# A graph layer's edge placement and gathers: shared overflow blocks, scans ahead of the moments, and a mask copied into pairs of columns

## The chip, the cores and the metric

The kernel runs on one core of a Trainium2 chip. The metric is the device time of one execution in microseconds. The engines are TensorE (PE; PEld is its weight load), VectorE (DVE), ScalarE (ACT), GpSimd (POOL) and SyncE (SP, which only issues DMAs here).

## The reference, cut to what matters

```python
xn = layernorm(x)                                   # x: 3125 x 256
gathered = edge_weight[:, None] * xn[dst]           # 50000 edges
support  = segment_sum(gathered, src, 3125)
x = x + relu(support @ w_gnn) + linear_attention(xn) # 8 heads, one batch of 3125
x = x + ffn(layernorm(x))                            # 8 experts, top 2, 256 -> 512 -> 256
```

The edges come sorted by dst. The change touches the graph layer alone.

## The kernel before, in words

**Placement of the edges (the front).** The nodes are 25 tiles (NT) of 125 (T). The 50000 edges lie in 391 columns of 128 partitions (J), which are 17 windows (NW) of 23 columns (COLS). DVE computes each edge's tile, a mask for each tile (`mask`, 128 x 25 x 392 in bf16) and running counts inside each window (`seen`, 25 scans). Then comes a loop over the 17 windows. For window w, PE makes the ranks of the edges with all-ones matmuls in two halves (`prefix`), DVE reduces these (`rank_f`, `spot_f`, `key`), makes a one-hot over lanes (`hot_lane`) and, for each of six fields of an edge (row in the tile, two parts of the table row, three bf16 parts of the weight), the product of mask and field (`fields`: columns a pair at a time, then tiles, then the two columns of the pair). PE's 31 matmuls (`place`) put every edge at its lane and its slot; ScalarE copies the result to `places`. A window and tile have one slot of 128 edges; what overflows goes to an 18th slot of the tile (C = NW + 1 = 18 slots, NB = 450 blocks). Should even that be too small, a slow branch adds the rest (`over_*`); it is not taken with these inputs.

Beside this loop, PE turns the normalised x tile by tile (`xturn`), multiplies by w_gnn (`gee`), and the result goes to a table in DRAM from which rows are gathered. ScalarE normalises x and makes the two copies of each tile. The order in which every engine walks through all this is one list made by `front()`: each item has a time (only an order, no microseconds) and each engine takes its own items in list order. `prefix` of window w stands at 10w and 10w + 2, `hot` and `field` at 10w + 4, `place` at 10w + 15, `xturn` of tile t at -30 + 4.5t and `gee` 3 behind it.

**The stages behind it.** A second list, made by `stages()`, orders the rest. For each of the 450 blocks GpSimd gathers 128 rows of the table by `slot_col` into a ring of RING = 12 buffers (`rows`); before a gather it waits until the block 12 earlier was multiplied (`block_added`). DVE makes one-hots of the rows (`onehot`, six blocks at a time), PE sums a tile over its 18 blocks. Between the blocks lie the projections for q, k, v (`qkv`), attention, routing of pairs of tiles to the experts (GpSimd: `send`), the experts' matmuls and the scatter that adds their result to the output (GpSimd: `give`). GpSimd, too, takes gathers, sends and gives in list order. Gathers begin when DVE has set `slots_set`.

Lines of the kernel before that the prediction's steps touch: L1056 to L1063 moments of x, L1084 scans, L1111 to L1120 reductions and keys, L1126 one-hot over lanes, L1135 products, L732 normalisation, L742 and L748 copies of a turn and a gee, L840 to L846 prefix matmuls, L869 turn, L879 gee, L856 and L859 place, L690 gathers, L699 sends, L709 gives, L899 sums of blocks.

Of the kernel before, what the change touches and what calls it, by code (L numbers as in the profile page):

```python
# [22 lines left out]
P = 128  # L23
# [9 lines left out]
LATE = 12  # L33
SPILL = 8
LN_SPLIT = 5
WAIT_PAIRS = 3
BIG = 65536.0
FIELDS = 6
C = NW + 1
NB = NT * C  # L40
HEADS, HD = 8, 32
NE, HID = 8, 512
# [5 lines left out]
PART = 6  # L48
RING = 12
ROOM = 26 * P  # L50
# [42 lines left out]


def update_of(k):

    return next(p for p in range(PAIRS) if k < full_slots(p))


def front():  # L100


    at = []
    for w in range(NW):
        at.append((10 * w, 1, "prefix", w, 0))
        at.append((10 * w + 2, 1, "prefix", w, 1))
        at.append((10 * w + 4, 2, "hot", w, 0))
        at.append((10 * w + 4, 3, "field", w, 0))
        at.append((10 * w + 15, 4, "place", w, 0))
    for t in range(NT):  # L110
        at.append((-30 + 4.5 * t, 5, "xturn", t, 0))
        at.append((-27 + 4.5 * t, 6, "gee", t, 0))
    return [(name, i, j) for _, _, name, i, j in sorted(at)]
# [71 lines left out]
def apart(eng, passed):  # L185


    eng.sem_inc(passed, 1)
# [27 lines left out]
def build(nc, x, src, dst, edge_weight, w_gnn, wq, bq, wk, bk, wv, bv, wo, bo, gamma, beta, Wr, br,  # L216
          W1, b1, W2, b2, out):
    ctx = ExitStack()
    with ctx:
# [35 lines left out]
        slot_w = sb("slot_w", [P, NT, C])  # L255
        slot_col = sb("slot_col", [P, NT, C], I32)


# [19 lines left out]
        key = sb("key", [P, NW, COLS + SPILL], BF16, early)  # L278
        over_w = sb("over_w", [P, J], F32, early)
        col_now = sb("col_now", [P, 1], I32, early)  # L280
        row_now = sb("row_now", [P, 1], F32, early)

        with ExitStack() as placing:
# [6 lines left out]
            bias_in = sb("bias_in", [P // 4 + NE, BIAS], F32, placing)  # L290
            zeros = sb("zeros", [P, 800], F32, placing)
            src_i = sb("src_i", [P, J], I32, placing)
            tile_i = sb("tile_i", [P, J], I32, placing)
            tile_f = sb("tile_f", [P, J], F32, placing)
            rest = sb("rest", [P, J], F32, placing)
            tile_b = sb("tile_b", [P, J], BF16, placing)
# [3 lines left out]
            big_b = sb("big_b", [P, P], BF16, placing)  # L300
            below = sb("below", [P, P], F32, placing)
            below_b = sb("below_b", [P, P], BF16, placing)
            first_not = sb("first_not", [P, J], BF16, placing)
            mask = sb("mask", [P, NT, J + 1], BF16, placing)
            seen = sb("seen", [P, NT, J], BF16, placing)
            spilled = sb("spilled", [P, NW, NT], F32, placing)
            spill_at = sb("spill_at", [P, NW, NT], F32, placing)
            spill_b = sb("spill_b", [P, NW, NT], BF16, placing)
            rank_f = sb("rank_f", [P, COLS], F32, placing)
# [4 lines left out]
            places = sb("places", [P, C, FIELDS, NT], BF16, placing)  # L314
            flag = sb("flag", [P, NW, COLS + SPILL], F32, placing)
            count = sb("count", [P, 3], F32, placing)
# [10 lines left out]

        rows = sb("rows", [P, RING, D])
        onehot = sb("onehot", [P, 2, PART, T])
        x_keep = sb("x_keep", [P, 3, D])  # L330
# [49 lines left out]
        many = sb("many", [P, NE])  # L380
        end_at = sb("end_at", [1, NE], I32)
        fill = rows[:, :, :].rearrange("p a n -> p (a n)")[:, 0:(NE + 1) * ROW].rearrange("p (e n) -> p e n", e=NE + 1)
# [4 lines left out]
        def prefix_p(w, half):  # L387
# [41 lines left out]
            "x_ready", "x_normed", "xn_turned", "xn_t_set", "g_mm", "g_copied"))  # L429
        g_stored = [sem(f"g_stored{i}") for i in range(2)]  # L430
        (mask_set, seen_set, spill_set, counted, prefix_mm, half_ranked, hot_set, field_set, placed, place_taken) = map(sem, (
            "mask_set", "seen_set", "spill_set", "counted", "prefix_mm", "half_ranked", "hot_set", "field_set", "placed", "place_taken"))
# [3 lines left out]
            "over_step"))  # L436
        slots_set = sem("slots_set")
        row_in = [sem(f"row_in{c}") for c in range(RING)]
# [120 lines left out]
        def _(sp):  # L559
# [17 lines left out]
            for k in range(8):  # L577
                w = N * D // T // 8
                sp.dma_start(extra.rearrange("(p a) n -> p (a n)", p=T)[:, k * w:(k + 1) * w], zeros[0:T, 0:w]).then_inc(zeros_out, 16)

# [75 lines left out]
        def _(pool):  # L656
# [27 lines left out]
            for name, p, q in plan:  # L684
                if name == "sum":
                    x_ = p
                    if x_ >= RING:
                        pool.wait_ge(block_added, x_ - RING + 1)
                        apart(pool, pool_passed)
                    pool.indirect_dma_start(rows[:, x_ % RING, :], None, table,  # L690
                                            bass.IndirectOffsetOnAxis(ap=slot_col[:, x_ // C, x_ % C:x_ % C + 1], axis=0))\
                        .then_inc(row_in[x_ % RING], 16)
                if name == "send":
# [21 lines left out]
        def _(act):  # L715
# [20 lines left out]
            for name, i, half in front_plan:  # L736
# [6 lines left out]
                if name == "gee":  # L743
                    t = i
                    act.wait_ge(g_mm, t + 1)
                    if t >= 2:
                        act.wait_ge(g_stored[t % 2], 16 * (t // 2))
                    act.activation(g_out[0:T, t % 2, :], g_p[0:T, :], ACT.Copy).then_inc(g_copied, 1)  # L748
                if name == "place":
                    w = i  # L750
                    act.wait_ge(placed, w + 1)
                    act.activation(places[:, w, :, :].rearrange("p f t -> p (f t)"), place_p[w % 2], ACT.Copy).then_inc(place_taken, 1)
                    if w == 1:
                        act.wait_ge(small_in, SMALL)
                        act.activation(bias_rows[:, :], bias_in[:, :], ACT.Copy).then_inc(bias_split, 1)
# [69 lines left out]
        def _(pe):  # L825
# [62 lines left out]
            for name, p, q in plan:  # L888
                n = tiles_of(p) if p < PAIRS else 0
                if name == "sum":  # L890
# [5 lines left out]
                    if x_ % PER_PAIR % PART == 0:  # L896
                        pe.wait_ge(onehot_set, i * parts_of(0) + part + 1)
                    pe.wait_ge(row_in[x_ % RING], 16 * (x_ // RING + 1))
                    pe.matmul(agg[t % 2][0:T, :], onehot[:, (i * parts_of(0) + part) % 2, x_ % PER_PAIR % PART, :], rows[:, x_ % RING, :],  # L899
                              start=c == 0, stop=c == C - 1).then_inc(block_added, 1)  # L900
# [127 lines left out]
        def _(dve):  # L1028
# [51 lines left out]
            s(m)  # L1080
            moments(LN_SPLIT, NT, 1)
            with nc.allow_low_precision(reason="counts up to 23 are whole numbers that bf16 holds"):
# [16 lines left out]
            dve.wait_ge(counted, 1)  # L1099
            s(dve.tensor_scalar(spilled[:, :, :], count_w.rearrange("p (w t) -> p w t", w=NW), -float(P), 0.0, ALU.add, ALU.max))  # L1100
            for w in range(1, NW):
                s(dve.tensor_tensor(spill_at[:, w, :], spill_at[:, w - 1, :], spilled[:, w - 1, :], ALU.add))
            dve.tensor_scalar(spill_b[:, :, :], spill_at[:, :, :], float(2 * P), None, ALU.min).then_inc(spill_set, 1)

            for name, i, half in front_plan:
# [15 lines left out]
                if name == "hot":  # L1121
                    w = i
                    n = COLS + SPILL
                    if w >= 2:
                        dve.wait_ge(placed, w - 1)
                    dve.tensor_tensor(hot_lane[:, w % 2, :, 0:n], lane_of[:, :, 0:n], key[:, w, 0:n].unsqueeze(1).to_broadcast([P, P, n]),  # L1126
                                      ALU.is_equal).then_inc(hot_set, 1)
                if name == "field":
                    w = i
                    lo, n = w * COLS, COLS  # L1130
                    if w >= 2:
                        dve.wait_ge(placed, w - 1)
                    n = COLS + 1
                    for f in range(FIELDS):
                        m = dve.tensor_tensor(fields[:, w % 2, f, :, :, :], mask[:, :, lo:lo + n].rearrange("p t (a u) -> p a t u", u=2),  # L1135
                                              vals[:, f, lo:lo + n].rearrange("p (a u) -> p a u", u=2).unsqueeze(2).to_broadcast([P, n // 2, NT, 2]),
                                              ALU.mult)
                    m.then_inc(field_set, 1)


            dve.wait_ge(bias_split, 1)
            dve.tensor_tensor(bias_rows[P // 4:, :], bias_in[P // 4:, :], bias_rows[P // 4:, :].bitcast(F32), ALU.subtract).then_inc(bias_split, 1)
            s(dve.tensor_scalar(flag[:, :, :], key[:, :, :], float(P), None, ALU.is_ge))
# [14 lines left out]
            dve.wait_ge(place_taken, NW + 1)  # L1158
            dve.scalar_tensor_tensor(slot_col[:, :, :], by_slot(1), float(P // 2), by_slot(2), ALU.mult, ALU.add)
            dve.tensor_copy(slot_row[:, :, :], by_slot(0))  # L1160
            s(dve.tensor_tensor(slot_w[:, :, :], by_slot(3), by_slot(4), ALU.add))
            s(dve.tensor_tensor(slot_w[:, :, :], slot_w[:, :, :], by_slot(5), ALU.add))
# [245 lines left out]
```

## Time and profile before

| | |
|---|---|
| time, median of 3 | 1140.59 us (1136.2 to 1140.68) |
| profiled execution, its own time | 1139.93 us |
| its span, granted clock | 1138.0 us, 0.837 |
| PE busy | 857.4 us (75%) |
| DVE busy | 666.4 us (59%) |
| POOL busy | 621.7 us (55%) |
| ACT busy | 235.5 us (21%) |
| first gather | 239.35 us |
| last gather | 992.98 us |

The shares are means over stages with different limits, so each stage has to be read by itself: its busy times, and the wait that ends last in it. A row of the timeline gives the start in the span, the busy time, engine, line, operation, output and inputs, the number of instructions merged, and in brackets the idle time ahead of it with what ended it. Successive instructions of one engine overlap a little.

### The profile page before, as it was taken

How to read it: one execution, taken by the hardware profiler on the slowest of the kernel's cores; microseconds unless marked ns; L12 is line 12 of the kernel's file. 1: busy time of each engine (PE TensorE's matmuls, PEld its weight loads, DVE VectorE, ACT ScalarE, POOL GpSimd, SP SyncE). 2: the span in 40 equal slices, each digit the busy share in tenths (PEclk: the TensorE clock that was granted, in tenths of full speed). 3: DMA queues.
4: the chain of work that ended last, by engine and by line, in shares of the span. 5: the costliest groups of instructions: out<-in, count | busy, mean ns of one | idle time of the engine just before them, and what ended most of it. 6: DMA issues, size and time to landing. Idle time of an engine off the chain costs nothing.

```text
span 1138.0 us, 14896 instructions
## 1 busy us (share of the span) xinstructions
PE 857.4 (75%) x4316; PEld 658.0 (58%) x4316; DVE 666.4 (59%) x1845; ACT 235.5 (21%) x550; POOL 621.7 (55%) x571
## 2 busy tenths in 40 slices
PE   1227766449998577978887788887978887878995
PEld 1115555439997355856665556565756565656774
DVE  6598999946776586565536455464545455552221
ACT  1003310004543120012212111120201121212442
POOL 0000000047777666767777777777777777741332
PEclk9658987769999767579889879697978889878998
DMA  5201121056556733444445444444444454433232
GB/s 157 71 9 33 33 78 54 1 168 194 136 133 165 268 93 97 110 125 118 128 114 131 111 132 117 125 115 124 105 109 123 117 126 114 121 74 72 47 57 33
DMA packets 81313, 120.56 MB, mean 106 GB/s; under 512 B 16593, under 2 KB 62272, under 8 KB 81236
## 3 DMA queue, kind: packets, MB, share of 16 engines
q0 software_dynamic: 36064, 72.86, 26.6%
q1 hardware_dynamic: 40164, 40.53, 11.9%
q10 hardware_dynamic: 5008, 6.22, 1.8%
q8 instruction: 39, 0.64, 0.2%
q14 instruction: 38, 0.31, 0.1%
HBM read 90.96 MB, written 28.55 MB: 105 GB/s over the span
## 4 chain that ended last, share of the span: by engine, by line
PE 38%; DVE 19%; DMA 18%; issue 12%; POOL 10%; ACT 2%; ACTq 1%; SPq 1%; POOLq 1%; DVEq 0%
PE bank L899 11%; DMA rows<-table,slot_col 7%; POOL rows L690 7%; DMA out<-y,x_blk 5%; DVE fields L1135 4%; PE bank L912 4%; DMA x_in<-in_x 3%; POOL out L709 3%; DVE hot_lane L1126 2%; PE bank L909 2%; DVE seen L1084 2%; PE bank L1000 2%; DMA x<-base 2%; PE bank L1009 1%; PE bank L1021 1%
## 5 line engine op out<-in xcount | busy, mean ns | idle before, releaser
L690 POOL DMA_INDIRECT rows<-table,slot_col x450 | 463.0, 1029 | 386.5 <-DVEq L1173 236.1
L899 PE MATMUL bank<-rows,onehot 128*125 128x256 f32 x900 | 304.2, 447 | 89.1 <-DMA rows<-table,slot_col 88.7
L899 PEld LDWEIGHTS bank<-rows,onehot 128*125 128x125 f32 x900 | 172.4, 217 | 138.8 <-DMA rows<-table,slot_col 97.0
L709 POOL DMA_INDIRECT out<-y,x_blk x56 | 91.7, 1638 | 101.3 <-DMA out<-y,x_blk 55.4
L1383 DVE TENSOR_TENSOR h_l<-bank,h_h 128x512 fp32r<-128x512 f32 x56 | 38.7, 691 | 128.7 <-ACT h_h L816 128.6
L699 POOL DMA_INDIRECT routed<-z,to_row x50 | 64.5, 1290 | 23.0 <-issue 21.5
L1188 DVE TENSOR_TENSOR onehot<-lane_row,slot_row 128x750 f32<-128x750 f32 x75 | 70.3, 937 | 8.4 <-PE bank L899 5.3
L1021 PE MATMUL bank<-w2h,h_h 128*128 x224 | 72.4, 323 | 0.0
L1190 DVE TENSOR_TENSOR onehot<-onehot,slot_w 128x750 f32<-128x750 f32 x75 | 70.6, 941 | 2.6
L1135 DVE TENSOR_TENSOR fields<-mask,vals 128x600 bf16<-128x600 bf16 x102 | 70.8, 763 | 0.0
L856 PE MATMUL bank<-fields,hot_lane 128*128 128x150 bf16 x391 | 43.7, 286 | 33.4 <-issue 33.4
L1380 DVE TENSOR_TENSOR x_l<-bank,x_h 128x256 fp32r<-128x256 f32 x56 | 23.3, 417 | 75.3 <-ACT x_h L806 75.3
L1022 PE MATMUL bank<-w2l,h_h 128*128 x224 | 66.4, 296 | 0.0
L1023 PE MATMUL bank<-w2h,h_l 128*128 x224 | 66.3, 296 | 0.0
L856 PEld LDWEIGHTS bank<-fields,hot_lane 128*128 128x128 bf16 x391 | 40.8, 150 | 35.9 <-issue 35.6
L811 ACT ACTIVATE h<-bank 128x512 f32<-128x512 f32 x56 | 33.4, 597 | 131.2 <-PE bank L1002 131.2
L821 ACT ACTIVATE y<-bank,x_blk 128x256 f32<-128x256 f32 x56 | 26.5, 474 | 152.2 <-PE bank L1023 152.2
L1000 PE MATMUL bank<-w1h,x_h 128*128 x112 | 56.0, 500 | 0.0
L879 PE MATMUL bank<-wg_s,xn_all 128*125 128x256 f32 x100 | 35.1, 484 | 20.2 <-ACT xn_all L742 20.2
L1021 PEld LDWEIGHTS bank<-w2h,h_h 128*128 128x128 f32 x224 | 45.4, 202 | 7.6 <-issue 0.9
L1001 PE MATMUL bank<-w1l,x_h 128*128 x112 | 49.4, 441 | 0.0
L1002 PE MATMUL bank<-w1h,x_l 128*128 x112 | 49.3, 441 | 0.0
(243 smaller groups left out, 1512.9 us busy)
## 6 DMA issues: line engine op xcount, KB each, us to landing
x_blk<-routed SPq DMA_DIRECT2D x56, 129.0 KB, 2.8
rows<-table,slot_col POOLq DMA_INDIRECT x450, 3.0
w2l<-in_L_ffn_W SPq DMA_DIRECT2D x8, 512.0 KB, 10.7
w1l<-in_L_ffn_W ACTq DMA_DIRECT2D x8, 512.0 KB
table<-g_out SPq DMA_DIRECT2D x25, 125.0 KB
extra<-zeros SPq DMA_DIRECT2D x8, 390.6 KB
x_keep<-in_x SPq DMA_DIRECT2D x25, 125.0 KB
extra_in<-extra SPq DMA_DIRECT2D x25, 125.0 KB
```

What stands on the lines that cost most here:

```text
L690: pool.indirect_dma_start(rows[:, x_ % RING, :], None, table, bass.IndirectOffsetOnAxis(ap=slot_col[:, x_ // C, x_ % C:x_ % C + 1], axis=0))\
L699: pool.indirect_dma_start(routed, bass.IndirectOffsetOnAxis(ap=to_row[0:T, p % 2, b, k:k + 1], axis=0), z[0:T, p % 2, b, k, :], None).then ...
L709: pool.indirect_dma_start(out, bass.IndirectOffsetOnAxis(ap=x_blk[:, k % XBUF, D + 1:ROW].bitcast(I32), axis=0), y[:, k % YBUF, :], None, ...
L856: pe.matmul(place_p[w % 2].rearrange("p (f t) -> p f t", f=FIELDS), hot_lane[:, w % 2, :, j], fields[:, w % 2, :, j // 2, :, j % 2], start ...
L899: pe.matmul(agg[t % 2][0:T, :], onehot[:, (i * parts_of(0) + part) % 2, x_ % PER_PAIR % PART, :], rows[:, x_ % RING, :], start=c == 0, sto ...
L1000: pe.matmul(h_p, x_h[:, k % 2, c, :], high, start=False, stop=False)
L1021: pe.matmul(y_p, h_h[:, c, :], high, start=False, stop=False)
L1022: pe.matmul(y_p, h_h[:, c, :], low, start=False, stop=False)
L1023: m = pe.matmul(y_p, h_l[:, c, :], high, start=False, stop=c == HC - 1)
L1135: m = dve.tensor_tensor(fields[:, w % 2, f, :, :, :], mask[:, :, lo:lo + n].rearrange("p t (a u) -> p a t u", u=2), vals[:, f, lo:lo + n]. ...
L1188: s(dve.tensor_tensor(now, iota_row[:, :].unsqueeze(1).to_broadcast([P, hi - lo, T]), row_of.unsqueeze(2).to_broadcast([P, hi - lo, T]), A ...
L1190: dve.tensor_tensor(now, now, w_of.unsqueeze(2).to_broadcast([P, hi - lo, T]), ALU.mult).then_inc(onehot_set, 1)
```

## The change

Three things. The 25 tiles share their overflow blocks in groups of SHARE = 3: the edges that overflow are put into lanes one tile behind another, so that one gather (`spill_col`, `spill_rows`) serves three tiles; each tile still multiplies its 18th block. The ring has 10 buffers for the other 17 blocks of a tile, and two for the overflow. DVE does the scans, the fields and the offsets of the overflow before the moments of tiles 5 to 24. ScalarE gets a new item `spread`: it copies the mask of one window into `mask_pair` (600 elements, in the order of `fields`), and DVE's six products read this; it stands at 10w - 14 and waits for the products of window w - 2. The turns and gees of tiles 5 to 24 move to 8 + 6.4(t - 5) and 3 behind. Some buffers are made smaller or shared.

```diff
+SHARE = 3
...
+GROUPS = -(-NT // SHARE)
...
-RING = 12
+RING = 10
...
+def sum_of(r):
+
+    return r // NW * C + r % NW
...
+        at.append((10 * w - 14, 4, "spread", w, 0))
     for t in range(NT):
-        at.append((-30 + 4.5 * t, 5, "xturn", t, 0))
-        at.append((-27 + 4.5 * t, 6, "gee", t, 0))
+        x_ = -40 + 4 * t if t < LN_SPLIT else 8 + 6.4 * (t - LN_SPLIT)
+        at.append((x_, 5, "xturn", t, 0))
+        at.append((x_ + 3, 6, "gee", t, 0))
...
-            flag = sb("flag", [P, NW, COLS + SPILL], F32, placing)
+            flag = sb("flag", [P, NW, COLS + SPILL], BF16, placing)
...
+            mask_pair = sb("mask_pair", [P, 2, (COLS + 1) // 2, NT, 2], BF16, placing)
...
-                sp.dma_start(extra.rearrange("(p a) n -> p (a n)", p=T)[:, k * w:(k + 1) * w], zeros[0:T, 0:w]).then_inc(zeros_out, 16)
+                sp.dma_start(extra.rearrange("(p a) n -> p (a n)", p=T)[:, k * w:(k + 1) * w].rearrange("p (r n) -> p r n", r=4), zeros[0:T, :].unsqueeze(1).to_broadcast([T, 4, w // 4])).then_inc(zeros_out, 16)
...
-                    x_ = p
-                    if x_ >= RING:
-                        pool.wait_ge(block_added, x_ - RING + 1)
-                        apart(pool, pool_passed)
-                    pool.indirect_dma_start(rows[:, x_ % RING, :], None, table,
-                                            bass.IndirectOffsetOnAxis(ap=slot_col[:, x_ // C, x_ % C:x_ % C + 1], axis=0))\
-                        .then_inc(row_in[x_ % RING], 16)
+                    t, c = divmod(p, C)
+                    r = t * NW + c
+                    if c < NW:
+                        if r >= RING:
+                            pool.wait_ge(block_added, sum_of(r - RING) + 1)
+                            apart(pool, pool_passed)
+                        pool.indirect_dma_start(rows[:, r % RING, :], None, table,
+                                                bass.IndirectOffsetOnAxis(ap=slot_col[:, t, c:c + 1], axis=0)).then_inc(row_in[r % RING], 16)
+                    elif t % SHARE == 0:
+                        g = t // SHARE
+                        if g >= 2:
+                            pool.wait_ge(block_added, (g - 1) * SHARE * C)
+                            apart(pool, pool_passed)
+                        pool.indirect_dma_start(spill_rows[:, g % 2, :], None, table,
+                                                bass.IndirectOffsetOnAxis(ap=spill_col[:, g:g + 1], axis=0)).then_inc(spill_in[g % 2], 16)
...
+                if name == "spread":
+                    w = i
+                    lo, n = w * COLS, COLS + 1
+                    if not w:
+                        act.wait_ge(mask_set, 1)
+                    if w >= 2:
+                        act.wait_ge(field_set, w - 1)
+                    act.activation(mask_pair[:, w % 2, :, :, :], mask[:, :, lo:lo + n].rearrange("p t (a u) -> p a t u", u=2), ACT.Copy).then_inc(spread_set, 1)
...
-                    pe.wait_ge(row_in[x_ % RING], 16 * (x_ // RING + 1))
-                    pe.matmul(agg[t % 2][0:T, :], onehot[:, (i * parts_of(0) + part) % 2, x_ % PER_PAIR % PART, :], rows[:, x_ % RING, :],
+                    if c < NW:
+                        r = t * NW + c
+                        pe.wait_ge(row_in[r % RING], 16 * (r // RING + 1))
+                        from_rows = rows[:, r % RING, :]
+                    else:
+                        g = t // SHARE
+                        pe.wait_ge(spill_in[g % 2], 16 * (g // 2 + 1))
+                        from_rows = spill_rows[:, g % 2, :]
+                    pe.matmul(agg[t % 2][0:T, :], onehot[:, (i * parts_of(0) + part) % 2, x_ % PER_PAIR % PART, :], from_rows,
...
-            moments(LN_SPLIT, NT, 1)
+            dve.sem_inc(mask_set, 1)
...
+            s(dve.tensor_reduce(spill_sum[:, :], spilled[:, :, :].rearrange("p w t -> p t w"), AX.X, ALU.add))
+            n = NT // SHARE * SHARE
+            first, sums = (a.rearrange("p (g i) -> p g i", i=SHARE) for a in (spill_at[:, 0, 0:n], spill_sum[:, 0:n]))
+            for i in range(1, SHARE):
+                s(dve.tensor_tensor(first[:, :, i], first[:, :, i - 1], sums[:, :, i - 1], ALU.add))
             for w in range(1, NW):
                 s(dve.tensor_tensor(spill_at[:, w, :], spill_at[:, w - 1, :], spilled[:, w - 1, :], ALU.add))
             dve.tensor_scalar(spill_b[:, :, :], spill_at[:, :, :], float(2 * P), None, ALU.min).then_inc(spill_set, 1)
+            moments(LN_SPLIT, NT, 1)
...
+                if name == "field" and i == 5:
+                    dve.wait_ge(bias_split, 1)
+                    dve.tensor_tensor(bias_rows[P // 4:, :], bias_in[P // 4:, :], bias_rows[P // 4:, :].bitcast(F32), ALU.subtract).then_inc(bias_split, 1)
                 if name == "field":
                     w = i
-                    lo, n = w * COLS, COLS
                     if w >= 2:
                         dve.wait_ge(placed, w - 1)
-                    n = COLS + 1
+                    dve.wait_ge(spread_set, w + 1)
+                    lo, n = w * COLS, COLS + 1
                     for f in range(FIELDS):
-                        m = dve.tensor_tensor(fields[:, w % 2, f, :, :, :], mask[:, :, lo:lo + n].rearrange("p t (a u) -> p a t u", u=2),
+                        m = dve.tensor_tensor(fields[:, w % 2, f, :, :, :], mask_pair[:, w % 2, :, :, :],
...
-            dve.wait_ge(bias_split, 1)
-            dve.tensor_tensor(bias_rows[P // 4:, :], bias_in[P // 4:, :], bias_rows[P // 4:, :].bitcast(F32), ALU.subtract).then_inc(bias_split, 1)
...
-            dve.scalar_tensor_tensor(slot_col[:, :, :], by_slot(1), float(P // 2), by_slot(2), ALU.mult, ALU.add)
+            dve.scalar_tensor_tensor(slot_col[:, :, :], by_slot(1), float(P // 2), by_slot(2), ALU.mult, ALU.add).then_inc(cols_set, 1)
             dve.tensor_copy(slot_row[:, :, :], by_slot(0))
+            n = NT // SHARE * SHARE
+            dve.wait_ge(cols_set, 1)
+            with nc.allow_low_precision(reason="row numbers under 3125 with zeros"):
+                dve.tensor_reduce(spill_col[:, 0:n // SHARE], slot_col[:, 0:n, NW].rearrange("p (g i) -> p g i", i=SHARE), AX.X, ALU.add)
+                dve.tensor_reduce(spill_col[:, n // SHARE:], slot_col[:, n:NT, NW].rearrange("p (g i) -> p g i", g=1), AX.X, ALU.add)
```

## Rows read from the trace of the kernel before

**Rows 1.** Windows: length, PE, PEld, DVE, ACT, POOL busy (instructions), granted clock, DMA share, GB/s
```profile
83.00:154.00 71.00, 54.33 (x377) 41.03 (x378) 64.75 (x106) 24.34 (x60) 0.00 (x0) 0.91 0.11 32
154.00:229.00 75.00, 41.64 (x330) 37.36 (x328) 71.53 (x117) 2.66 (x9) 0.00 (x0) 0.72 0.12 45
...
248.00:360.00 112.00, 111.43 (x651) 100.99 (x651) 73.57 (x143) 51.63 (x158) 87.60 (x81) 0.98 0.61 167
...
600.00:700.00 100.00, 82.56 (x385) 60.04 (x384) 54.80 (x182) 17.79 (x37) 78.06 (x73) 0.88 0.47 120
```

**Rows 2.** Waits from 535 to 1000: total us, times, longest
```profile
PE bank L899 <- DMA rows<-table,slot_col: 73.5, 60, 3.3
POOL rows L690 <- issue: 70.1, 230, 0.3
...
POOL rows L690 <- PE bank L899: 12.2, 40, 0.3
```

**Rows 3.** Timeline of POOL: start, busy, line, idle time ahead
```profile
505.74 1.20 POOL L699 DMA_INDIRECT routed<-z,to_row  x1 [3.79 <-issue]
...
866.07 0.94 POOL L690 DMA_INDIRECT rows<-table,slot_col  x1 [0.30 <-issue]
```

**Rows 4.** Timeline of PE: the block of tile 20 beside gather 375
```profile
865.31 1.05 PE L899 MATMUL bank<-rows,onehot 128*125 128x256 f32 x2
```

**Rows 5.** Timeline of DVE ahead of the loop
```profile
42.13 6.63 DVE L1056 BATCH_NORM_STATS2 stat<-x_in 125x6 f32<-125x256 f32 x20 [14.44 <-DMA x_in<-in_x]
...
52.93 21.67 DVE L1084 TENSOR_TENSOR_SCAN seen<-first_not,mask 128x391 bf16<-128x391 bf16 x25
...
87.37 3.66 DVE L1135 TENSOR_TENSOR fields<-mask,vals 128x600 bf16<-128x600 bf16 x6
```

**Rows 6.** Timeline of DVE in rounds 8 and 9; costliest groups, one row
```profile
157.70 3.62 DVE L1135 TENSOR_TENSOR fields<-mask,vals 128x600 bf16<-128x600 bf16 x6
...
163.33 2.29 DVE L1126 TENSOR_TENSOR hot_lane<-lane_of,key 128x3968 bf16<-128x3968 bf16 x1
165.54 4.77 DVE L1135 TENSOR_TENSOR fields<-mask,vals 128x600 bf16<-128x600 bf16 x6
...
228.47 0.95 DVE L1142 TENSOR_TENSOR bias_rows<-bias_in,bias_rows 8x768 fp32r<-8x768 f32 x1
...
L1190 DVE TENSOR_TENSOR onehot<-onehot,slot_w 128x750 f32<-128x750 f32 x75 | 70.6, 941 | 2.6
```

**Rows 7.** Timeline of ACT: two copies, of 256 and of 1024 elements
```profile
24.71 0.38 ACT L748 ACTIVATE g_out<-bank 125x256 f32<-125x256 f32 x1 [2.22 <-PE bank L879]
...
277.35 1.07 ACT L785 ACTIVATE w2h<-w2l 128x1024 fp32r<-128x1024 f32 x1
```

**Rows 8.** Timelines of ACT, PE and DVE: one chain, and two rows of an earlier one
```profile
107.91 0.59 ACT L732 ACTIVATE x_in<-x_in,rs 125x256 f32<-125x256 f32 x1
...
108.55 0.43 PE L869 MATMUL bank<-ident,x_in 125*128 125x125 f32 x2 [0.98 <-ACT x_in L732]
108.82 0.31 PE L840 MATMUL bank<-seen,ones_b 128*128 128x275 bf16 x1
...
109.29 0.44 DVE L1111 TENSOR_REDUCE rank_f<-bank 128x11 f32<-128x275 f32 x1 [0.44 <-PE bank L841]
...
109.46 1.13 PE L879 MATMUL bank<-wg_s,xn_all 128*125 128x256 f32 x4 [0.20 <-ACT xn_all L742]
110.42 0.31 PE L840 MATMUL bank<-seen,ones_b 128*128 128x300 bf16 x1
...
111.08 0.47 DVE L1111 TENSOR_REDUCE rank_f<-bank 128x12 f32<-128x300 f32 x1 [1.34 <-PE bank L846]
...
85.49 0.59 ACT L732 ACTIVATE x_in<-x_in,rs 125x256 f32<-125x256 f32 x1
...
89.14 0.44 PE L840 MATMUL bank<-seen,ones_b 128*128 128x275 bf16 x1
```

**Rows 9.** Timeline of SP: the eight zero writes
```profile
154.09 12.10 SPq L579 DMA_DIRECT2D extra<-zeros  x8
```

More of the change, by code:

```diff
@@ L256, in build @@
         slot_col = sb("slot_col", [P, NT, C], I32)
+        spill_col = sb("spill_col", [P, GROUPS], I32)
         early = ExitStack()
@@ L278, in build @@
         key = sb("key", [P, NW, COLS + SPILL], BF16, early)
-        over_w = sb("over_w", [P, J], F32, early)
         col_now = sb("col_now", [P, 1], I32, early)
@@ L290, in build @@
             bias_in = sb("bias_in", [P // 4 + NE, BIAS], F32, placing)
-            zeros = sb("zeros", [P, 800], F32, placing)
+            zeros = sb("zeros", [P, 200], F32, placing)
             src_i = sb("src_i", [P, J], I32, placing)
@@ L294, in build @@
             tile_f = sb("tile_f", [P, J], F32, placing)
+            over_w = tile_f
             rest = sb("rest", [P, J], F32, placing)
@@ L300, in build @@
             big_b = sb("big_b", [P, P], BF16, placing)
-            below = sb("below", [P, P], F32, placing)
+            below = rest[:, 0:P]
             below_b = sb("below_b", [P, P], BF16, placing)
@@ L305, in build @@
             seen = sb("seen", [P, NT, J], BF16, placing)
+            mask_pair = sb("mask_pair", [P, 2, (COLS + 1) // 2, NT, 2], BF16, placing)
             spilled = sb("spilled", [P, NW, NT], F32, placing)
             spill_at = sb("spill_at", [P, NW, NT], F32, placing)
+            spill_sum = sb("spill_sum", [P, NT], F32, placing)
             spill_b = sb("spill_b", [P, NW, NT], BF16, placing)
@@ L328, in build @@
         rows = sb("rows", [P, RING, D])
+        spill_rows = sb("spill_rows", [P, 2, D])
         onehot = sb("onehot", [P, 2, PART, T])
@@ L380, in build @@
         many = sb("many", [P, NE])
-        end_at = sb("end_at", [1, NE], I32)
+        end_at = other_rank[0:1, 0, :].bitcast(I32)
         fill = rows[:, :, :].rearrange("p a n -> p (a n)")[:, 0:(NE + 1) * ROW].rearrange("p (e n) -> p e n", e=NE + 1)
@@ L430, in build @@
         g_stored = [sem(f"g_stored{i}") for i in range(2)]
+        spread_set = sem("spread_set")
         (mask_set, seen_set, spill_set, counted, prefix_mm, half_ranked, hot_set, field_set, placed, place_taken) = map(sem, (
@@ L436, in build @@
             "over_step"))
-        slots_set = sem("slots_set")
+        slots_set, cols_set = sem("slots_set"), sem("cols_set")
+        spill_in = [sem(f"spill_in{i}") for i in range(2)]
         row_in = [sem(f"row_in{c}") for c in range(RING)]
```

## The prediction, made before the result was known

> **What bounds the kernel now.** I read the windows first, because this kernel is two programs in a row [rows 1]. Until about 229 us it places the edges: from 83 us on VectorE is busy 64.75 us of 71 and 71.53 of 75, so in this front VectorE sets the time. From 248 to 360 TensorE is busy 111.43 us of 112. In the 600 to 700 stretch, which stands for all of 507 to 993, TensorE is busy 82.56 us and GpSimd 78.06.
>
> The shares would make TensorE the bound of the last stretch too. The waits say otherwise [rows 2]: between 535 and 1000 TensorE waits 73.5 us for gathered rows, while GpSimd waits for nothing but its own 0.3 us of issue, 230 times. Its timeline shows it [rows 3]: a gather takes 0.95 us and 0.30 us of issue, so 1.25 us, one behind the other. The last idle time longer than that is the 3.79 us ahead of the send at 505.74 (which waits for routing, hence for DVE and PE); the last gather is at 992.98, and from 507 to there GpSimd has no idle time above 0.35 us. So 507 to 993 is GpSimd's queue, and what is taken out of it comes off the time. Ahead of 505.74 TensorE and the routing chain are the bound, and gathers saved there buy nothing. After 993 comes a tail of experts and adding scatters that the change does not touch; it shifts with what is ahead of it.
>
> **Shared overflow blocks.** Before, each of 25 tiles has 18 gathers, 450. After, 25 x 17 = 425 and one overflow gather for each of 9 groups, 434. Of the 16 removed, six belong to tiles up to 8, before the send at 505.74, and count for nothing. Ten (tiles 10, 11, 13, 14, 16, 17, 19, 20, 22, 23) lie in GpSimd's stretch: 10 x 1.25 = 12.5 us [rows 3]. TensorE still does all 450 blocks; it can follow, since it idles 73.5 us for rows.
>
> Against this stands the ring of 10 in place of 12. A gather now waits for the block that lies 10 ordinary blocks back. Counting gathers and blocks along the two timelines, that block is done at least 1.6 us ahead of the gather nearly everywhere after 507. The tight place is tile 20: gather 375 is issued at 866.07, and the block that it would wait for (365) is the first of those at 865.31 to 866.36 [rows 3, 4], no margin left; tiles 21 and 22 have about half a microsecond. I take 1.5 us for all of these, bounds 0 and 10 (if GpSimd stalls two ring places, 2.5 us, in each of four pairs of tiles). Around 500 two gathers come 3 us later, in the shadow of the send's 3.79 us. From 248 to 505 a smaller lead costs nothing, TensorE being the bound. This part: -12.5 + 1.5 = **-11**, bounds -12.5 and -2.
>
> **Scans ahead of the moments.** DVE stands idle 14.44 us at 42.13 for the big load of x [rows 5]. The scans (21.67 us) and what follows them up to the first reduction at about 83, 30 us in all, need only the edges. They now start where DVE falls idle, at 42.13 - 14.44 = 27.7, and the moments come at about 58, when x has long landed. That is -14.4 at the start of the loop. Added there: one reduction of 425 (0.5 us, by the 300-element one of 0.47 [rows 8]) and two small additions, 1.0 together. The first product group, which ended at 91.0 (87.37 + 3.66), would end at 77.6.
>
> **The products.** A round of the loop is 4.22 us of reductions, keys and the one-hot (161.32 to 165.54) and six products: 3.62 us in even rounds, 4.77 in odd ones, where columns start on an odd element [rows 6], so 0.61 and 0.785 each with their overlap. The one-hot beside them, also bf16 with two tensors, does 3968 elements in 2.29 us; at that rate 600 take 0.35. So the products run far below the rate of packed pairs, and what differs is the mask read as lone pairs, each in another row of it. After the change the mask is one run. What remains odd is vals: one pair read 25 times. DVE reads a repeated word at full rate in the one-hot weighting: 750 f32 elements with w_of repeated, 941 ns [rows 6], no slower than its 750 elements at one each. So I take 0.39 for even rounds. In odd ones vals still starts off a word; between 0.39 and 0.39 + 0.175 (the present difference) I take 0.47. Bounds for all: 0.35, and 0.61 to 0.785 as now.
>
> The Trainium skill's Vector Engine (DVE) Microarchitecture Reference, section 5.2, says that a port streams at full rate only while its elements come in runs of at least two adjacent 4-byte words, and charges 1.73 ns against 1.05 where a source hops every word. The mask's pairs are such hops and the row agrees (300 words by 1.73 is 0.52 us plus a fixed part, against 0.61 measured). Taken to the letter it speaks against this change: the pairs of vals are lone words too, and the products would stay at 0.61. The sum by it is the first rival.
>
> **The copies and their wait.** ScalarE's copy of 600 elements: 1024 take 1.07 us and 256 take 0.38 [rows 7], so 0.7; with hops it may be 1.0. Its 17 copies lie beside DVE's rounds, and DVE never waits for one directly, being two rounds ahead. But the copy of round w+2 waits for the products of round w, and ScalarE is in order. Behind it stand the normalisation of an x tile and the copies of its turn; behind these, in PE's order, the prefix matmuls of round w+1; and DVE needs those right after the products of round w. Before, PE did them while DVE made the one-hot. So wherever an xturn lies between 10w+6 and the prefixes of 10w+10 and 10w+12, DVE stands still. The links are in [rows 8]: normalisation (107.91) to turn 0.64; turn to prefix 0.27; prefix half 0 to reduction 0.47, half 1 0.66; normalisation over turn, copy and gee to the next prefix (110.42) 2.51, and 3.65 at the lower clock (85.49 to 89.14). With 0.77 for copy and semaphore:
> - turn ahead of half 0 (xturn at 59.2, 129.6): 0.77 + 0.64 + 0.27 + 0.47 = 2.15, twice
> - turn and gee ahead of half 0 (46.4, 116.8): 0.77 + 2.51 + 0.47 = 3.75, twice
> - turn between the halves (20.8, 40, 91.2, 110.4): 0.77 + 0.64 + 0.27 + 0.66 less the first reduction 0.44 = 1.9, four times
> - turn ahead of half 0, gee ahead of half 1 (8, 27.2, 78.4, 97.6): 0.77 + 2.51 + 0.66 - 0.44 = 3.5, four times
>
> That is 33.4 us, and about 46 with the slower links. The granted clock was 0.91 in 83 to 154 and 0.72 behind it [rows 1]; I take 39.
>
> **The front's sum.** First products end at 77.6 - 6 x 0.22 = 76.3. Sixteen rounds: 16 x 4.22 = 67.5; products 8 x 2.34 + 8 x 2.82 = 41.3; waits 39; the bias subtraction, moved into the loop, 0.85. That is 225, against 229.4 where the same work ends now (bias included, 228.47 + 0.95 [rows 6]). With 0.5 us for the two reductions to spill_col ahead of slots_set the front gives **-4**: of some 42 us gained by scans and products, the new wait takes nearly all. The zero writes move with the last gee, from 154.09 [rows 9] to about 205. They should land before 235; if not, SP's first loads and the 4 MB of w2l are late, whose first use (277.35 [rows 7]) leaves some 10 us of cover.
>
> **Sum.** -4 - 11 = -15 on the profiled execution's 1139.93, so **1125**; that execution lies 0.7 below the median of 1140.59, which changes nothing. A measurement of this kernel tells 0.5%, 5.7 us, from no change.
>
> **Rivals.**
> 1. The products stay at 0.61 in every round, the copy only aligning the odd ones. For it: vals stays a lone pair. Against it: the repeated f32 word at full rate. Front: 77.6 + 16 x (4.22 + 3.66) + 0.85 + 39 = 243.5, so +14.5; total +3.5, **1143**. Chance 0.13.
> 2. Slower: the products keep both prices (odd ones because vals still starts off a word) while the wait is added. Eight odd rounds more by 1.1 us: front +23, total +12, **1152**. It turns the sign once the products save less than 12 of the 70.8 us that they take (27 in the forecast: -15 + 27 = +12 without it), and can be measured below 6. Chance 0.09.
> 3. The ring of 10 eats the gathers: GpSimd waits for PE in each pair and the main part gives 2 to 4. **1133** to 1136. For it: 40 times a block was the last releaser of a gather already [rows 2]. Against it: each within 0.3 us. Chance 0.12.
> 4. Products at 0.35 in all rounds and the fast links: front -4 - 5 - 5.6, total -26, **1114**. Chance 0.12.
> 5. The change does not serialise: ScalarE's wait is hidden after all, and the front gives -42. **1087**. The queue orders speak against it. Chance 0.02.
>
> My forecast (1118 to 1131) has 0.49; 0.03 is left for something unseen, on the slow side.
>
> **The numbers.** Range 1112 to 1146: it holds the forecast, rivals 1 and 3 and most of 4, and leaves out 2 and 5. Faster: 0.49 + 0.12 + 0.02 + a third of rival 3, 0.67. Same: most of 1 and two thirds of 3, 0.20. Slower: 0.13.
>
> **What would show it.** The first products end near 76 us, and the big moments stand behind them without idle time ahead. Products: about 2.3 and 2.8 us for six. Rows of DVE's first reduction with 2 to 4 us of idle time released by PE in twelve rounds of sixteen, and ScalarE's copies waiting for DVE's products. Slots set near 234 in place of 238. The send of the fourth pair still idle for routing, ten gathers fewer behind it, and GpSimd's waits for PE below 2 us behind 507. I am wrong if the products are above 3.4 us a round, if the idle time ahead of the reductions is under 25 or over 50 us in all, or if GpSimd shows waits of a microsecond and more for PE's blocks.

## The result and the profile after

The changed kernel takes 1146.47 us (median of 20 runs, 1140.36 to 1151.37), the kernel before in the same runs 1139.70 (1130.49 to 1143.42). The ratio is 1.0061, 95% interval 1.0042 to 1.0080: slower by 0.6%, where 1125 and "faster" were forecast. The profiled execution took 1146.51 us (span 1144.7, granted clock 0.840), against 1139.93 (1138.0, 0.837).

The loss lies ahead of the gathers. These are GpSimd's first gather, the fourth send, one gather of a shared overflow block, the last gather and the first send behind it:

```profile
257.49 1.16 POOL L707 DMA_INDIRECT rows<-table,slot_col  x1 [254.20 <-DVEq L1223]
...
522.81 1.20 POOL L722 DMA_INDIRECT routed<-z,to_row  x1 [1.91 <-issue]
...
548.69 0.96 POOL L714 DMA_INDIRECT spill_rows<-table,spill_col  x1 [0.31 <-issue]
...
998.27 0.95 POOL L714 DMA_INDIRECT spill_rows<-table,spill_col  x1 [0.31 <-issue]
999.53 1.21 POOL L722 DMA_INDIRECT routed<-z,to_row  x1 [0.31 <-issue]
```

The first gather comes at 257.49 where it came at 239.35: 18.1 us later, and 4 earlier was forecast. From it to the end of the span are 887.2 us, before 898.65: 11.4 less, and 11 was forecast. The second program did what was said of it; the first missed by 22 us.

Windows of the front (length, busy time of PE, PEld, DVE, ACT, POOL, granted clock, DMA share, GB/s), to set beside the first two of [rows 1]:

```profile
83.00:154.00 71.00, 45.63 (x304) 36.26 (x302) 48.18 (x84) 18.98 (x42) 0.00 (x0) 0.76 0.06 18
154.00:229.00 75.00, 47.89 (x315) 37.83 (x316) 49.40 (x89) 18.50 (x41) 0.00 (x0) 0.77 0.09 26
```

DVE was busy 64.75 and 71.53 us there. Now it is busy 48.18 and 49.40, and no other engine reaches 50: nothing is the bound by its busy time, so a chain of waits is. TensorE's granted clock fell in the first window from 0.91 to 0.76.

DVE's timeline, from the small reduction for the overflow through the first two rounds:

```profile
53.57 0.97 DVE L1139 TENSOR_REDUCE spill_sum<-spilled 128x25 f32<-128x425 f32 x1
...
58.81 6.63 DVE L1094 BATCH_NORM_STATS2 stat<-x_in 125x6 f32<-125x256 f32 x20
...
73.92 2.37 DVE L1182 TENSOR_TENSOR fields<-mask_pair,vals 128x600 bf16<-128x600 bf16 x6
78.78 0.45 DVE L1155 TENSOR_REDUCE rank_f<-bank 128x11 f32<-128x275 f32 x1 [2.49 <-PE bank L872]
81.69 0.47 DVE L1155 TENSOR_REDUCE rank_f<-bank 128x12 f32<-128x300 f32 x1 [2.47 <-PE bank L877]
...
85.41 4.25 DVE L1182 TENSOR_TENSOR fields<-mask_pair,vals 128x600 bf16<-128x600 bf16 x6
```

The moments stand at 58.81 with no idle time ahead of them, and the first products end at 76.29, as against 91.03 in [rows 5]. Six products take 2.37 us in an even round and 4.25 in an odd one (3.62 and 4.77 in [rows 6]). Ahead of both reductions of round 1 DVE waits for PE, 4.96 us together. ScalarE's and PE's timelines beside these waits:

```profile
76.33 0.73 ACT L779 ACTIVATE mask_pair<-mask 128x600 bf16<-128x600 bf16 x1 [26.28 <-DVE fields L1182]
76.97 0.58 ACT L755 ACTIVATE x_in<-x_in,rs 125x256 f32<-125x256 f32 x1
78.32 0.38 ACT L765 ACTIVATE xn_all<-bank 128x250 f32<-128x250 f32 x1 [0.77 <-PE bank L900]
```

```profile
77.61 0.68 PE L900 MATMUL bank<-ident,x_in 125*128 125x125 f32 x2 [18.14 <-ACT x_in L755]
78.08 0.44 PE L871 MATMUL bank<-seen,ones_b 128*128 128x275 bf16 x1
...
78.75 2.07 PE L910 MATMUL bank<-wg_s,xn_all 128*125 128x256 f32 x4
80.62 0.46 PE L871 MATMUL bank<-seen,ones_b 128*128 128x300 bf16 x1
```

Read it as one chain. The products of round 0 end at 76.29; ScalarE, which has waited 26.28 us for them, makes the copy for round 2; then the normalisation, PE's turn, the prefix of round 1, and DVE goes on at 78.78. The gee stands ahead of the second half. In each row PE's work is that of the lower clock: gee 2.07 us and prefix 0.44, against 1.13 and 0.31 in [rows 8].

Over the whole loop DVE's idle time is 49.6 us (before 3.2) and its products are 8 x 4.245 + 9 x 2.37 = 55.3 us (before 70.8). The zero writes of [rows 9] now read

```profile
219.49 27.46 SPq L594 DMA_DIRECT2D extra<-zeros  x8
```

so their issue is over at 247, ahead of the loads that SP starts at 257.39 once slots_set is there. They stand later than forecast (205) and take longer than the 12.10 us of [rows 9], but nothing waits for them: ScalarE's first use of w2l comes 37.5 us behind the first gather (295.00), as against 38.0 before (277.35).

### The profile page after: what moved, and what is told of

Its sections match the earlier page's. It is cut to its first block, busy times and chain, and to the rows that moved or that the text cites. A ratio compares the mean times of both kernels' runs of the same rounds, so it can differ in the third digit from the quotient of the medians.

```text
span 1144.7 us, 14901 instructions
## 1 busy us (share of the span) xinstructions
PE 851.2 (74%) x4316; PEld 653.7 (57%) x4316; DVE 655.0 (57%) x1850; ACT 248.7 (22%) x567; POOL 607.8 (53%) x555
## 4 chain that ended last, share of the span: by engine, by line
PE 47%; DVE 18%; DMA 11%; issue 11%; POOL 9%; ACT 2%; ACTq 1%; POOLq 0%; DVEq 0%; SPq 0%
PE bank L937 12%; DMA rows<-table,slot_col 8%; POOL rows L707 5%; DVE fields L1182 4%; PE bank L950 4%; POOL out L732 3%; PE bank L1038 3%; PE bank L1059 2%; PE bank L947 2%; PE bank L1047 2%; PE bank L1039 2%; PE bank L1040 2%; DVE seen L1122 2%; PE bank L1034 2%; PE bank L1061 2%
## 5 line engine op out<-in xcount | busy, mean ns | idle before, releaser
L707 POOL DMA_INDIRECT rows<-table,slot_col x425 | 439.9, 1035 | 405.3 <-DVEq L1223 254.2
L937 PE MATMUL bank<-rows,onehot 128*125 128x256 f32 x850 | 284.5, 441 | 94.1 <-DMA rows<-table,slot_col 93.6
L937 PEld LDWEIGHTS bank<-rows,onehot 128*125 128x125 f32 x850 | 158.3, 213 | 142.4 <-DMA rows<-table,slot_col 106.6
L900 PE MATMUL bank<-ident,x_in 125*128 125x125 f32 x50 | 15.0, 398 | 86.4 <-ACT x_in L755 85.9
L900 PEld LDWEIGHTS bank<-ident,x_in 125*128 125x128 f32 x50 | 7.3, 190 | 93.3 <-ACT x_in L755 72.2
L842 ACT ACTIVATE h<-bank 128x512 f32<-128x512 f32 x56 | 33.4, 597 | 124.3 <-PE bank L1040 124.3
L910 PE MATMUL bank<-wg_s,xn_all 128*125 128x256 f32 x100 | 41.9, 562 | 18.1 <-ACT xn_all L765 18.0
L1182 DVE TENSOR_TENSOR fields<-mask_pair,vals 128x600 bf16<-128x600 bf16 x102 | 55.3, 611 | 0.0
L887 PEld LDWEIGHTS bank<-fields,hot_lane 128*128 128x128 bf16 x391 | 41.2, 150 | 14.4 <-issue 13.7
```

The costliest lines, as they stand in the source:

```text
L707: pool.indirect_dma_start(rows[:, r % RING, :], None, table, bass.IndirectOffsetOnAxis(ap=slot_col[:, t, c:c + 1], axis=0)).then_inc(row_i ...
L887: pe.matmul(place_p[w % 2].rearrange("p (f t) -> p f t", f=FIELDS), hot_lane[:, w % 2, :, j], fields[:, w % 2, :, j // 2, :, j % 2], start ...
L1182: m = dve.tensor_tensor(fields[:, w % 2, f, :, :, :], mask_pair[:, w % 2, :, :, :], vals[:, f, lo:lo + n].rearrange("p (a u) -> p a u", u= ...
```

## The experiments

Each ratio is to the kernel before, measured in the same runs, with its 95% interval.

**Scans ahead of the moments, alone.** The kernel before with one part of the change, the moments of tiles 5 to 24 behind the scans, the fields and the overflow offsets, and the turns moved to fit:

```diff
-        at.append((-30 + 4.5 * t, 5, "xturn", t, 0))
-        at.append((-27 + 4.5 * t, 6, "gee", t, 0))
+        x_ = -40 + 4 * t if t < LN_SPLIT else 3 + 4.5 * (t - LN_SPLIT)
+        at.append((x_, 5, "xturn", t, 0))
+        at.append((x_ + 3, 6, "gee", t, 0))
...
-            moments(LN_SPLIT, NT, 1)
...
+            moments(LN_SPLIT, NT, 1)
```

> The kernel before with one part of the change: DVE does scans, fields and overflow offsets ahead of the moments of tiles 5 to 24, and the turns of these tiles stand behind the first two prefix items (at 3 + 4.5(t - 5) in the order), as they must. No copies, no shared blocks. My theory: the 14.4 us in which DVE stood idle for x are filled and nothing else changes, so the time is the kernel before less 13 to 14.4, about 1126. Rival: the turns, now beside the loop for longer, make DVE wait for the prefixes, and half of it is lost (about 1133).

Measured: 1124.05 us, ratio 0.9842 (0.9787 to 0.9897). First gather 227.19, 12.2 us earlier; the loop starts with its products at 73.6, and DVE waits 5.1 us in it. The 14.4 us of idle time for x are given to the scans and come back nearly whole.

**Shared overflow blocks, alone.** The changed kernel without the copies, with the moments and the turns where they were, but with 434 gathers and the ring of 10:

```diff
-        at.append((10 * w - 14, 4, "spread", w, 0))
...
-        x_ = -40 + 4 * t if t < LN_SPLIT else 8 + 6.4 * (t - LN_SPLIT)
-        at.append((x_, 5, "xturn", t, 0))
-        at.append((x_ + 3, 6, "gee", t, 0))
+        at.append((-30 + 4.5 * t, 5, "xturn", t, 0))
+        at.append((-27 + 4.5 * t, 6, "gee", t, 0))
...
-                        m = dve.tensor_tensor(fields[:, w % 2, f, :, :, :], mask_pair[:, w % 2, :, :, :],
+                        m = dve.tensor_tensor(fields[:, w % 2, f, :, :, :], mask[:, :, lo:lo + n].rearrange("p t (a u) -> p a t u", u=2),
```

> The kernel before with one part of the change: shared overflow blocks and the ring of 10. Moments, turns and products as before. My theory: ten gathers of 1.25 us fall out of GpSimd's stretch and the smaller ring costs 1 to 2 us, so -10 to -12, about 1129; front longer by about 1.5 us of small reductions. Rival: the ring of 10 makes GpSimd wait for blocks, -2 to -4, about 1136.

Measured: 1126.73 us, ratio 0.9899 (0.9855 to 0.9943), with the first gather at 239.54, where it was. The saved gathers are worth the 11 us forecast or a little more. (The profiled execution, 1121.00, is the fastest of the four.) So two of the three parts gain, 16 and 13 us, and the loss must lie in the third or in their meeting; the run without copies below settles it.

**The copy later in ScalarE's order.** The changed kernel with one number changed, so that the copy for window w + 2 stands at 10w + 13 in place of 10w + 6: behind every turn and gee that stands ahead of the prefixes of window w + 1, and behind these prefixes themselves, in the list:

```diff
-        at.append((10 * w - 14, 4, "spread", w, 0))
+        at.append((10 * w - 7, 4, "spread", w, 0))
```

> The changed kernel with one number altered: the copy of window w stands at 10w - 7 in the order instead of 10w - 14, so that ScalarE meets its wait for the products of window w - 2 only after the prefixes of window w - 1 have been served. Same work on every engine. My theory (the wait of ScalarE, inherited by PE and DVE, costs some 50 us of DVE's idle time): DVE's idle time in the loop falls below 15 us and the time to 1100 to 1112. Rival: the copies are dear in themselves or DVE is slowed by ScalarE reading the same memory; then nothing changes, 1141 to 1151.

Measured: 1100.76 us, ratio 0.9649 (0.9609 to 0.9689). DVE's idle time in the loop falls from 49.6 to 7.9 us and the first gather comes at 217.7, 39.8 earlier than in the changed kernel; the products take the same 55.3. (The profiled execution is the slowest of the five, 1107.79; so its span shows less of the gain than the median.) Round 1 in DVE's timeline, to set beside the waits of 2.49 and 2.47 above:

```profile
74.58 2.37 DVE L1182 TENSOR_TENSOR fields<-mask_pair,vals 128x600 bf16<-128x600 bf16 x6
76.86 1.05 DVE L1155 TENSOR_REDUCE rank_f<-bank 128x11 f32<-128x275 f32 x2
...
81.17 4.25 DVE L1182 TENSOR_TENSOR fields<-mask_pair,vals 128x600 bf16<-128x600 bf16 x6
```

Both reductions follow the products at once. The copies are as many and as long as before; what cost the time was who stood behind them.

**The values in windows of their own.** The changed kernel with vals stored as 17 windows of 24 columns, so that each window starts on a whole 4-byte word:

```diff
-            vals = sb("vals", [P, FIELDS, J + 1], BF16, placing)
+            vals = sb("vals", [P, FIELDS, NW, COLS + 1], BF16, placing)
...
-                                              vals[:, f, lo:lo + n].rearrange("p (a u) -> p a u", u=2).unsqueeze(2).to_broadcast([P, n // 2, NT, 2]),
+                                              vals[:, f, w, :].rearrange("p (a u) -> p a u", u=2).unsqueeze(2).to_broadcast([P, n // 2, NT, 2]),
```

> The changed kernel with vals stored in windows of 24 columns instead of 23, so that its pairs start on a word in odd windows too. Order of the copies as in the change. My theory: six products of an odd round fall from 4.25 us to 2.37 like those of even rounds, 8 x 1.9 = 15 us, and the time to about 1131. Rival: what makes odd rounds slow is something else (the buffer they write, a parity of the copies), they stay at 4.25 us and the time at 1146.

Measured: 1135.89 us, ratio 0.9963 (0.9937 to 0.9988). Rounds 0 and 1:

```profile
75.67 2.37 DVE L1188 TENSOR_TENSOR fields<-mask_pair,vals 128x600 bf16<-128x600 bf16 x6
80.53 0.44 DVE L1161 TENSOR_REDUCE rank_f<-bank 128x11 f32<-128x275 f32 x1 [2.48 <-PE bank L872]
83.07 0.47 DVE L1161 TENSOR_REDUCE rank_f<-bank 128x12 f32<-128x300 f32 x1 [2.10 <-PE bank L877]
...
86.79 2.37 DVE L1188 TENSOR_TENSOR fields<-mask_pair,vals 128x600 bf16<-128x600 bf16 x6
```

The odd round's products fall from 4.25 to 2.37 us with nothing changed in the mask or in the output: the whole surcharge was where the pair of vals starts. All products are now 17 x 2.37 = 40.3 us, 15.0 less, and the first gather is 15.2 us earlier. The time gained 10.6 of these: between the first gather and the fourth send 271.0 us pass in place of 265.3; why is not shown. The waits stay, 47.2 us.

**No copies.** The changed kernel with the item `spread` taken out and the products reading the mask itself:

```diff
-        at.append((10 * w - 14, 4, "spread", w, 0))
...
-                        m = dve.tensor_tensor(fields[:, w % 2, f, :, :, :], mask_pair[:, w % 2, :, :, :],
+                        m = dve.tensor_tensor(fields[:, w % 2, f, :, :, :], mask[:, :, lo:lo + n].rearrange("p t (a u) -> p a t u", u=2),
```

> The changed kernel without ScalarE's copies: the products read the mask as before, everything else (shared blocks, scans first, turns at 8 + 6.4(t - 5)) as in the change. My theory: DVE's waits in the loop fall from 49.6 us to under 10, the products rise from 55.3 us to 71; so -40 + 15, about 1120, which is also what the two other parts give alone (1124 and 1127 against 1140: 16 + 13 together give 1111; hence 1110 to 1122). Rival: the waits come from the new places of the turns and not from the copies; then the waits stay near 50 and the time rises to about 1160.

Measured: 1113.91 us, ratio 0.9782 (0.9740 to 0.9824). Rounds 0 and 1:

```profile
74.05 3.64 DVE L1172 TENSOR_TENSOR fields<-mask,vals 128x600 bf16<-128x600 bf16 x6
77.61 1.05 DVE L1146 TENSOR_REDUCE rank_f<-bank 128x11 f32<-128x275 f32 x2
...
81.90 4.78 DVE L1172 TENSOR_TENSOR fields<-mask,vals 128x600 bf16<-128x600 bf16 x6
```

DVE's idle time in the loop is 0.3 us and the products are back at 3.64 to 3.69 and 4.68 to 4.78. Against the changed kernel this is 32.6 us less: the copies, as they were put, saved 15 us of products and brought 49 of waiting.

**Three buffers.** The copy at its old place in the list, but into three buffers in turn, so that it waits for the products of window w - 3:

```diff
-                    if w >= 2:
-                        act.wait_ge(field_set, w - 1)
-                    act.activation(mask_pair[:, w % 2, :, :, :], ...
+                    if w >= 3:
+                        act.wait_ge(field_set, w - 2)
+                    act.activation(mask_pair[:, w % 3, :, :, :], ...
```

> The changed kernel with three mask buffers: the copy of window w stands where the change put it, at 10w - 14, but waits for the products of window w - 3, which are long done. My theory: the wait is the cost and not the place in the order; DVE's waits fall below 12 us and the time is that of the copy at 10w - 7, 1098 to 1108. Rival: ScalarE's copy ahead of the normalisation costs in itself by its 0.73 to 0.88 us; then a good part of the 50 us stays and the time is above 1120.

Measured: 1101.28 us, ratio 0.9684 (0.9639 to 0.9729), DVE's idle time 1.6 us, first gather 210.69. The copies in ScalarE's timeline follow without a wait:

```profile
80.53 0.89 ACT L779 ACTIVATE mask_pair<-mask 128x600 bf16<-128x600 bf16 x1
...
88.95 0.73 ACT L779 ACTIVATE mask_pair<-mask 128x600 bf16<-128x600 bf16 x1
```

and DVE's reductions of round 1 follow the products of round 0:

```profile
74.28 2.37 DVE L1182 TENSOR_TENSOR fields<-mask_pair,vals 128x600 bf16<-128x600 bf16 x6
76.57 1.05 DVE L1155 TENSOR_REDUCE rank_f<-bank 128x11 f32<-128x275 f32 x2
```

Copy, length and place in the list are as in the changed kernel; only what the copy waits for is another. So it is that wait, handed on to the normalisations behind it, that held DVE.

**Later and aligned.** Both repairs, the copy at 10w - 7 and vals in windows:

> The changed kernel with both repairs: the copy at 10w - 7 and vals in windows of 24 columns. My theory: 15 us of products less than with the later copy alone, of which some is lost because rounds of 6.6 us are shorter than what PE and ScalarE need for one; 1087 to 1096. Rival: PE's chain of a round is the bound by now and nothing is gained over 1101.

Measured: 1092.22 us (1088.84 to 1098.62), ratio 0.9598 (0.9545 to 0.9651), the fastest version here. Beside the later copy alone that is 8.5 us less time for 15.0 us less of products. First gather 203.1, products 40.3 us, DVE's idle time 8.0. Its window over the first stretch of the loop has PE busier than the changed kernel's 45.63 us, at 0.99 of the clock in place of 0.76:

```profile
83.00:154.00 71.00, 56.37 (x459) 45.29 (x458) 61.09 (x130) 29.98 (x67) 0.00 (x0) 0.99 0.10 28
```

**A ring of 8.** The kernel with the later copy, whose 17 ordinary blocks go through 8 buffers in place of 10 (the tile keeps its size):

```diff
-RING = 10
+RING = 8
...
-        rows = sb("rows", [P, RING, D])
+        rows = sb("rows", [P, 10, D])
```

> The copy at 10w - 7 and a ring of 8 buffers in place of 10, all else the same. It doubles the shortening of the ring. My theory: the ring of 10 costs 1 to 2 us; at 8 the blocks that a gather waits for lie within its margin in every pair of tiles, some 3 us each in seven pairs, 1110 to 1125. Rival: GpSimd is never near the ring's end and the time stays at 1101 +- 3; or TensorE starves between sends, above 1130.

Measured: 1102.13 us, ratio 0.9693 (0.9642 to 0.9744), beside 0.9649 (0.9609 to 0.9689) with ten: the intervals overlap, and the two can't be told apart. The loss that was expected did not come. GpSimd's largest wait behind the fourth send is

```profile
891.64 0.94 POOL L707 DMA_INDIRECT rows<-table,slot_col  x1 [1.00 <-PE bank L937]
```

and the six above 0.35 us between there and the last gather add up to 1.4 us above the usual 0.30 (with ten buffers two, 0.3 us). The profiled execution with 8 had a clock of 0.877 against 0.852, so PE's lead in the two is not quite the same. No run has a ring of 12 beside the rest of the change, so the step from 12 to 10 is not measured by itself.

## Why the prediction was wrong

**Right: the second program.** Sixteen gathers fewer, ten of them in GpSimd's stretch: fourth send to the next send behind the gathers 476.7 us where it was 488.5, 11.8 less, where 12.5 - 1.5 = 11 was forecast. That first gather to end is 11.4 less, too, is in part luck: ahead of the fourth send 1.1 us are gained (265.3 us for 266.4) and in the tail, which was to stay as it was, 1.4 are lost (145.2 for 143.8). The fourth send still waits for routing (1.91 us of idle time; 3.79 in [rows 3]), so the gathers saved ahead of it bought little here. That they buy nothing is not general: in the run with the shared blocks alone the stretch ahead of that send took 262.5 us, 3.9 less than before, and the send had waited 0.43. GpSimd never idles above 0.35 us behind it: the 1.5 us for the ring were nearer 0, and neither this nor the run with 8 buffers shows rival 3's waits in each pair.

**Right: the start of the loop and the even products.** First products end at 76.29 (76.3 forecast; the small reduction took 0.97 and not 0.5), six even products 2.37 (2.34). The moments' move gained what its working said: in the run without copies, where the products of round 0 are as before, they end at 77.69 (77.6 forecast).

**Right in kind: the wait.** The chain named (copy, normalisation, turn, prefix, reduction) is the one in the trace, and the run with three buffers shows that the copy's wait is its head. By classes, measured against forecast: turn ahead of half 0 3.03 and 3.01 us (2.15); turn and gee ahead of half 0 4.96 and 5.56 (3.75); turn between the halves 2.15 to 2.92 (1.9); turn and gee astride 4.96 to 5.10 (3.5). They sum to 47.4.

**Wrong: the size of the wait, 49.6 us for 39.** The prediction had 33.4 with the links of the higher clock and 46 with those of the lower, and took a value between them by the clock of the kernel before, 0.91 and 0.72. That was the first step that failed: it priced the new chain at the old clock. In the changed kernel the clock is 0.76 in the first window and 0.77 in the second, and the links are those of the lower level, 1.2 GHz: PE has stood idle ahead of them (18.14 us ahead of the turn above). In the twelve rounds that the prediction counted the gee behind the turn takes 1.84 to 2.07 us, and in eleven of them the last prefix ahead of DVE's wait takes 0.44 to 0.46 for its first matmuls (round 9 has 0.32). That is 7 us, from 39 to 46. Another 1.4 lie beyond the 46, about what the copies take above their estimate (0.73 and 0.88, for 0.7). A round that the count had left out adds 2.15: round 7, whose normalisation stood behind ScalarE's copy of a placed window. Together +10.6 us. That PE's idling brought the clock down is read from windows (PE busy 54.33 and 45.63 us, clock 0.91 and 0.76; with both repairs 56.37 and 0.99); no run separates the one from the other.

**Wrong: the odd products, 4.245 us for 2.82.** This is the second step that failed. The prediction gave 0.47 each, charging at most the surcharge that the odd start had beside a hopping mask (0.175, from [rows 6]). Without the hops it is larger, 0.71 against 0.39: the odd start costs 0.31 on a mask in one run and 0.175 on a hopping one, so taking the hops away from an odd round leaves 0.71 of 0.785. The prediction gave no reason why the surcharge should shrink. Its bounds (0.785 at the top) held it, the value chosen did not. Eight rounds by 1.43 are +11.4 us. The run with aligned vals shows cause and size: 4.25 becomes 2.37.

11.4 + 10.6 = 22.0, the whole way from -4 to +18 at the first gather. The forecast of -15 had room for either term alone (-3.6 or -4.4 would have been left) and not for both (+7), and it held no case in which both went wrong at once.

**The rivals.** The time came out near rival 1 (1143), by luck and not by its mechanism: there all products stay at 0.61, while here the even ones take 0.39. The Trainium skill's Vector Engine (DVE) Microarchitecture Reference, section 5.2, asks for runs of at least two adjacent words for the full rate. By it the repeated single word of vals would hold the products at 0.61; the trace's 2.37 us for six doesn't bear this out for a word that is read again and again, while it fits the mask, whose pairs did hop. Rival 2 (odd products keep their price, the wait is added) was half right: its odd rounds, 4.77 in [rows 6], came to 4.25, its even ones did not stay.

## What to carry to other kernels

An in-order engine hands its waits on to everything queued behind it. Before a helper's copy goes into such a queue, look which of the items behind it feed the engine that it is meant to relieve, and give it a buffer more or a later place; here the same 17 copies cost 33 us or gained 13, by one number in a list. Price a new chain whose engines stand idle between its links at the lower clock as well as at the old one; here it ran at the lower one in nearly every round. And measure a read's surcharge with the other surcharges gone: here the two overlapped, and taking one away left most of the sum.

## What the runs showed of the hardware

- **A pair of bf16 that starts off a word is dear when it is re-read.** Products of 600 bf16, in sixes: 2.37 us with both sources starting on a word, 4.25 with vals alone off a word, 3.66 with the mask hopping and both aligned, 4.7 to 4.8 with both faults. The Trainium skill's Vector Engine (DVE) Microarchitecture Reference, section 5.1, says that 4-byte alignment makes no difference to the mode in which two bf16 sources run. These rows show the time, not the mode, and the time nearly doubles; for the time the measurement decides.
- **A single word read 25 times costs little or nothing:** 0.39 us for 600 elements, beside 0.35 by the rate of the one-hot, and 0.61 with a hopping mask.
- **ScalarE's copy of pairs** that hop from row to row takes 0.73 us for 600 elements from an aligned start and 0.88 from an odd one; 0.7 was the estimate from contiguous copies.
- **The ring's depth** was worth nothing measurable from 10 to 8, although GpSimd issues with hardly a pause: its waits above the usual 0.30 us came to 1.4 us in all with 8, beside 0.3 with 10.
